# A sort woven into the dense rounds, row gathers in input order, and message products in row tiles

### Which function is being tuned?

```python
# attention layer (twice), loops included in src and dst
xh = (h @ W.T).reshape(N, H, C)
e = leaky_relu(alpha_s[src] + alpha_d[dst], 0.2)
ex = exp(e - segment_max(e, dst)[dst])
alpha = ex / segment_sum(ex, dst)[dst]
h = h + relu(layer_norm(mean_heads(segment_sum(xh[src] * alpha, dst)) + b))
...
x = layernorm(x + h @ out_W.T + out_b)
# message passing (edge_index_t = [src, dst]: sums go to src, states come from dst)
edge_mats = (bond_features @ W_bond + b_bond).reshape(-1, 32, 32)
h = x
for _ in range(4):
    msg = einsum('eij,ej->ei', edge_mats, h[nbr])
    agg = segment_sum(msg, dst, num_segments=n_atoms)
    h = gru_cell(agg, h, W_ih, W_hh, b_ih, b_hh)
x = layernorm(x + h)
```

### Which lines change?

The sort becomes a generator whose operations are handed out, some per dense round, between VectorE's other work; its turns sit in rounds 9 to 22 and its decoding in round 30 and later. The dense loop is unrolled for its first 32 rounds for this. The node rows are gathered by the unsorted lists, from the start, into rows of 65 words (source row, destination row, source number), stored as a table of edges, and then gathered once, by the sorted edge numbers. The first attention layer reads those 65-word rows (ScalarE splits them into the staging tiles, which a DMA did). The flags of the second order move to just ahead of the second layer's logits, and the first layer's scan flags go to another tile than the payload's. In the message product each of the four matmuls reads only the 32 partitions that its block of the weights occupies.

```diff
+XROW = 2 * XF + 1
+TURN0, TURNS, DECODE, AHEAD = 9, 14, 30, 32
+        edge_x = dram("edge_x", (EP, XROW), F32)
-        r1 = sb("r1", T * HF)
+        r1 = sb("r1", T * XROW)
...
             def exchange(width, mirrored):
...
+                sorted_so_far(dve)
                 v.tensor_tensor(olo, lo, hi, ALU.min)
-                chain_dv(dve, v.tensor_tensor(ohi, lo, hi, ALU.max))
+                yield
+                counted(v.tensor_tensor(ohi, lo, hi, ALU.max))
                 cur[0] = 1 - cur[0]
-
-            def turn(sign):
-
-                dve.sem_inc(s_turn, 1)
-                turns[0] += 1
-                dve.wait_ge(s_turned, turns[0])
+                yield
...
+            for n in range(TURNS):
+                sorted_so_far(dve)
+                dve.sem_inc(s_turn, 1)
+                yield "turn"
+                turned(n, turn_sign[:, n // 2, :] if n % 2 == 0 else None)
+                yield
+                for width in [1 << j for j in range(n // 2 + 1 if n % 2 == 0 else 8, 0, -1)]:
+                    yield from exchange(width, False)
...
+                if at_.turn() is not None:
+                    after(pe, n_f3, at_, -3)
+                    sort_turn(pe, at_.turn())
...
                 if at_.has(-2):
                     after(pe, n_h1, at_, -2)
                     after(pe, n_f3, at_, -3)
+                    if at_.turn() is not None:
+                        pe.wait_ge(s_read, at_.turn() + 1)
                     split(2, dv[:, D_WC[1]:D_WC[1] + P], h1b[at_.ring(-2, 2)], n_z3)
...
+                if at_.known:
+                    sort_some(20 if at_.turn() is not None else 2)
                 if at_.has(-3):
                     scaled(at_, -3, two(2), dcol(D_BC[1]), wide(rs3), n_r3, n_f3)
                     shifted(at_, -3, 1, rs3, n_f3, n_a3)
+                if at_.turn() is not None:
+                    assert stop[0] == "turn"
+                    stop[0] = None
+                    sort_some(1)
...
+                if at_.known:
+                    sort_some(6)
...
+                if at_.known:
+                    sort_some(2)
...
+                if at_.known:
+                    sort_some(5 if at_.turn() is not None and at_.turn() % 2 else 3)
...
-                for j in range(2):
-                    t = mm(ps[:, 3 + 2 * r + j, :], lhs, uw4[:, 2 * r + j, :], start=True, stop=True)
-                t.then_inc(mg_mm, 1)
+                for j in range(2 * r, 2 * r + 2):
+                    rows = slice(XF * j, XF * j + XF)
+                    mm(ps[:, 3 + j, :], lhs[rows], uw4[rows, j, :], start=True, stop=True).then_inc(mg_mm, 1)
...
-                dve.wait_ge(mg_mm, w + r + 1)
+                dve.wait_ge(mg_mm, 2 * (w + r) + 2)
...
-            sort_pe(pe)
             dense_pe(pe)
...
-            sort_dve(dve)
+            edge_lists(dve)
             dense_dve(dve)
...
                 val[2](dve)
-                if l == 0:
-                    flags_dve(dve, 1)
-                tile_flags(dve, ns_f)
+                tile_flags(dve, ns_f, (steps0, steps)[l])
...
+            pool.wait_ge(ld_keys, 32)
+            for t in range(T):
+                for d, ends in ((0, src_t), (1, dst_t)):
+                    nc.gpsimd.indirect_dma_start(
+                        rows_x[:, t, d * XF:(d + 1) * XF], None, x, bass.IndirectOffsetOnAxis(ap=ends[:, t:t + 1], axis=0)
+                    ).then_inc((got_even, got_odd)[t // BT % 2], 16)
+                    counts[t // BT % 2] += 16
+                if t == BT:
+                    pool.wait_ge(pay_ready, 1)
+                if t > BT and t % BT == 4:
+                    put_block(t // BT - 1)
+                if t == BT * (EB - 1):
+                    exchange_lists()
+            put_block(EB - 1)
             pool.wait_ge(lists_read, 1)
-            gather(at_step(src_d), src.rearrange("(n o) -> n o", o=1), at_step(idx_d), got_src)
-            pool.wait_ge(got_src, ALL)
-            gather_blocks([(lambda t: xg[:, 0, t, :], x, at_step(src_d)),
-                           (lambda t: xg[:, 1, t, :], x, at_step(key_d))], x_in)
+            pool.wait_ge(put_x, 16 * EB)
+            gather_blocks([(lambda t: rows_x[:, t, :], edge_x, at_step(idx_d))], x_in)
             pool.wait_ge(put_edges, 16)
             gather(lambda t: pay_s[:, t, :], edge_tab, at_step(idx_s), got_pay)
```

More of the change, by code:

```diff
@@ L52 @@
 K_IOTA = 4 * P + 6
-K_EDGE = K_IOTA + 512
+K_EDGE = K_IOTA + P
 K_JUNK = K_EDGE + T
@@ L193, in build @@
                                                                           "lists_read"))
-        got_src, got_pay, put_pay, put_pos, got_pos = (sem(n) for n in ("got_src", "got_pay", "put_pay", "put_pos",
+        put_x, got_pay, put_pay, put_pos, got_pos = (sem(n) for n in ("put_x", "got_pay", "put_pay", "put_pos",
                                                                         "got_pos"))
@@ L211, in build @@
         sc = sem("sc")
-        pw = r1[:, 0:V_END]
+        pw = r2[:, 0:V_END]
         fill = alpha[:, 0:128]
@@ L219, in prep_sp @@
         def prep_sp(sp):
-            sp.dma_start(kc[:], consts).then_inc(ld, 16)
+            sp.dma_start(kc[:, 0:K_EDGE], consts[:, 0:K_EDGE]).then_inc(ld, 16)
+            sp.dma_start(kc[:, K_EDGE:K_END], consts[:, K_IOTA + 512:K_IOTA + 512 + 2 * T]).then_inc(ld, 16)
             sp.dma_start(wt[:], weights).then_inc(ld, 16)
@@ L326, in build, with sorted_so_far, counted @@
         odd = r3[:, 5120:5121]
-        s_turn, s_turned, s_dv = sem("s_turn"), sem("s_turned"), sem("s_dv")
+        s_turn, s_turned, s_read, s_dv = sem("s_turn"), sem("s_turned"), sem("s_read"), sem("s_dv")
+        rows_x = r1[:].rearrange("p (t c) -> p t c", c=XROW)
         n_dv = [0]
-        turns = [0]
-        def chain_dv(dve, ins):
+        def sorted_so_far(dve):
+            dve.wait_ge(s_dv, n_dv[0])
+        def counted(ins):
             ins.then_inc(s_dv, 1)
             n_dv[0] += 1
-            dve.wait_ge(s_dv, n_dv[0])
@@ L336, in sort_start, with edge_lists @@
-        def sort_start(dve):
+        def edge_lists(dve):
             v = nc.vector
-            keyf, mag = lay_f[:, 0:2 * T], lay_g[:, 0:2 * T]
-            edge_i, gray, bit = lay_h[:, 0:T], lay_i[:, 0:P], lay_i[:, P:P + 7 * P // 7]
             dve.wait_ge(ld_keys, 32)
+            v.tensor_copy(rows_x[:, :, 2 * XF].bitcast(I32), src_t)
             v.tensor_copy(pay_si[:, :, 0], src_t)
[L343 to L371, removed]
@@ L373, in sort_dve @@
+            v.tensor_copy(pay_si[:, :, 1], dst_t).then_inc(pay_ready, 1)
         def sort_dve(dve):
             v = nc.vector
-            cur = [1]
+            cur = [0]
             def exchange(width, mirrored):
@@ L394, in turn, with turned @@
+            def turned(n, sign):
                 o = pair[1 - cur[0]].rearrange("p (g c) -> p g c", g=4)
-                i = ps[:, turns[0] % 2, :].rearrange("p (g c) -> p g c", g=4)
+                i = ps[:, 2, :].rearrange("p (g c) -> p g c", g=4)
+                dve.wait_ge(s_turned, n + 1)
                 if sign is None:
-                    chain_dv(dve, v.tensor_copy(o, i))
+                    m = v.tensor_copy(o, i)
                 else:
-                    chain_dv(dve, v.tensor_tensor(o, i, sign.unsqueeze(1).broadcast_to([P, 4, P]), ALU.mult))
+                    m = v.tensor_tensor(o, i, sign.unsqueeze(1).broadcast_to([P, 4, P]), ALU.mult)
+                m.then_inc(s_read, 1)
+                dve.wait_ge(s_read, n + 1)
@@ L400, in turn @@
                 cur[0] = 1 - cur[0]
-            sort_start(dve)
+            keyf, mag = lay_f[:, 0:2 * T], lay_g[:, 0:2 * T]
+            edge_i, gray, bit = lay_h[:, 0:T], lay_i[:, 0:P], lay_i[:, P:2 * P]
+            v.tensor_copy(edge_i, k(K_EDGE, T))
+            yield
+            v.memset(pair[0][:], FAR)
+            yield
+            v.tensor_copy(keyf[:, 0:T], dst_t)
+            yield
+            counted(v.tensor_copy(keyf[:, T:2 * T], src_t))
+            yield
+            sorted_so_far(dve)
@@ new lines, in sort_dve @@
+            v.tensor_single_scalar(lay_i[:, 0:2 * T], keyf, float(MID), ALU.is_lt)
+            yield
+            counted(v.tensor_single_scalar(keyf, keyf, float(MID), ALU.subtract))
+            yield
+            sorted_so_far(dve)
+            counted(v.scalar_tensor_tensor(out=keyf, in0=keyf, scalar=-1.0, in1=keyf, op0=ALU.mult, op1=ALU.max))
+            yield
+            sorted_so_far(dve)
+            counted(v.tensor_single_scalar(mag, keyf, float(LIFT), ALU.add))
+            yield
@@ new lines, in sort_dve @@
+            sorted_so_far(dve)
+            v.tensor_single_scalar(lay_i[:, 0:2 * T], lay_i[:, 0:2 * T], 31, ALU.logical_shift_left)
+            yield
+            counted(v.tensor_single_scalar(mag, mag, IDX_BITS, ALU.logical_shift_left))
+            yield
+            sorted_so_far(dve)
+            counted(v.tensor_tensor(mag, mag, lay_i[:, 0:2 * T], ALU.bitwise_or))
+            yield
```

(169 more changed lines are left out.)

42 lines of the change are left out of this document (15 added, 27 removed).

### Where does the old version spend its time?

One profiled execution on the slowest core, in us unless ns is written; L12 is line 12 of the kernel. 1 busy time (PEld: TensorE's weight loads), 2 busy tenths in 40 slices (PEclk: granted clock), 3 DMA queues, 4 the chain that ended last, 5 costly groups with the idle time before them and its releaser, 6 DMA issues.

```text
span 4862.4 us, 40621 instructions
## 1 busy us (share of the span) xinstructions
PE 3598.8 (74%) x11204; PEld 1889.9 (39%) x11204; DVE 3356.9 (69%) x4040; ACT 1761.6 (36%) x2740; POOL 3164.9 (65%) x3159
## 2 busy tenths in 40 slices
PE   2599999766288762775788888797887898788650
PEld 2244444456143362442343333333443444344330
DVE  6666666318577704997487787698799699789740
ACT  0366666324266610003566666212211311311230
POOL 0477777777377777722777777773774776477276
PEclk9999999758699955557899999898999999899875
DMA  2122333230131152101211111301651452254000
GB/s 61 35 87 96 104 99 107 94 128 6 57 113 59 42 180 87 61 31 56 69 44 46 39 32 30 52 1 34 36 35 42 31 39 36 38 39 37 35 13 12
DMA packets 215437, 272.82 MB, mean 56 GB/s; under 512 B 92932, under 2 KB 148196, under 8 KB 212724
## 3 DMA queue, kind: packets, MB, share of 16 engines
q1 hardware_dynamic: 113700, 218.31, 13.3%
q0 software_dynamic: 101584, 52.75, 12.5%
HBM read 105.87 MB, written 132.84 MB: 49 GB/s over the span
## 4 chain that ended last, share of the span: by engine, by line
POOL 32%; DVE 25%; issue 20%; PE 13%; ACT 6%; DMA 2%; DVEq 1%; ACTq 0%; SPq 0%; POOLq 0%
POOL r L2601 15%; DVE r L1883 6%; POOL nst L2575 4%; POOL h_tab L2583 4%; PE ps L1856 4%; POOL small L2575 4%; POOL out L2583 4%; DVE r L1301 2%; DVE r L1787 2%; DVE r L1764 2%; DVE r L1182 2%; ACT r L1717 1%; ACT r L1700 1%; DVE r L1760 1%; DVE r L385 1%
## 5 line engine op out<-in xcount | busy, mean ns | idle before, releaser
L2601 POOL DMA_INDIRECT r<-agg_tab,small x588 | 570.6, 970 | 362.5 <-issue 192.1
L1856 PE MATMUL ps<-l,stage 128*128 128x512 f32 x1176 | 539.6, 602 | 19.5 <-DVE alpha L1875 19.5
L2575 POOL DMA_INDIRECT r<-x_tab,small x392 | 398.4, 1016 | 129.3 <-issue 127.9
L2601 POOL DMA_INDIRECT r<-x_in,small x392 | 396.7, 1012 | 126.8 <-issue 124.6
L1638 PE MATMUL ps<-r,wt 128*128 128x512 f32 x496 | 281.4, 650 | 140.7 <-ACT r L1709 139.1
L2583 POOL DMA_INDIRECT x_tab<-r,small x196 | 202.5, 1033 | 220.6 <-ACTq L1458 158.8
L1856 PEld LDWEIGHTS ps<-l,stage 128*128 128x128 f32 x1176 | 213.8, 192 | 244.1 <-issue 214.2
L1760 DVE TENSOR_TENSOR r<-r 128x512 f32<-128x512 f32 x248 | 172.0, 694 | 188.5 <-ACT r L1700 187.6
L2583 POOL DMA_INDIRECT h_tab<-r,small x196 | 209.5, 1069 | 132.5 <-ACTq L1451 70.4
L1717 ACT ACTIVATE r<-r,wt 128x512 f32<-128x512 f32 x248 | 179.0, 722 | 310.1 <-DVE r L1787 310.1
L1652 PE MATMUL ps<-r,wt 128*128 128x512 f32 x496 | 275.5, 639 | 21.3 <-DVE r L1770 21.3
(11 more groups left out here) (386 smaller groups left out, 8702.6 us busy)
## 6 DMA issues: line engine op xcount, KB each, us to landing
h_tab<-r SPq DMA_DIRECT2D x49, 512.0 KB, 3.7
r<-x_in SPq DMA_DIRECT2D x49, 256.0 KB, 2.9
x_tab<-stage SPq DMA_DIRECT2D x49, 256.0 KB, 3.7
x1d_tab<-stage SPq DMA_DIRECT2D x49, 256.0 KB, 4.0
stage<-r SPq DMA_DIRECT2D x14, 896.0 KB, 4.8
r<-x1d_tab SPq DMA_DIRECT2D x49, 256.0 KB, 2.6
ht_dram<-r SPq DMA_DIRECT2D x7, 1792.0 KB, 7.7
r<-ht_dram SPq DMA_DIRECT2D x7, 1792.0 KB, 7.5
```

What stands on the lines that cost most here:

```text
L1856: t = mm(ps[:, 3 + 2 * r + j, :], lhs, uw4[:, 2 * r + j, :], start=True, stop=True)
L2575: nc.gpsimd.indirect_dma_start(rows(t), None, table, bass.IndirectOffsetOnAxis(ap=index(t), axis=0)).then_inc(done, 16)
L2601: nc.gpsimd.indirect_dma_start(rows(t), None, table, bass.IndirectOffsetOnAxis(ap=index(t), axis=0)).then_inc((got_even, got_odd)[t // BT ...
```

### What were the times without the change?

| | us |
|---|---|
| Median of 3 runs | 4883.27 (4882.46 to 4884.81) |
| Profiled execution, its own time | 4864.22 |
| Its span | 4862.4 |
| TensorE busy | 3598.8 (74%) |
| VectorE busy | 3356.9 (69%) |
| ScalarE busy | 1761.6 (36%) |
| GpSimd busy | 3164.9 (65%) |
| Mean granted TensorE clock | 0.863 of full speed |

### What happened to the run time?

Run time went down by 3.7%.

| | us |
|---|---|
| Before, median of 4 runs | 4882.86 (4877.14 to 4884.81) |
| After, median of 4 runs | 4698.67 (4697.28 to 4700.55) |
| Ratio | 0.9625 (0.9608 to 0.9642) |
| Span of the profiled execution | 4862.4 before, 4698.7 after |

The medians differ by 184 us, the profiled executions by 163.7 us. The kernel before, measured beside the experiments, had medians of 4866.6 and 4864.6 us; so traces are compared with traces here, and the time of an experiment with the kernel before in its own session.

A forecast was written before the change was run, and what follows sets the result against it. The sort running alone and 784 gathers were taken to bound the front, TensorE the dense rounds, VectorE the message stages. 4883 - 145 (earlier first scan) - 30 (row tiles) = 4708 us; predicted 4705, range 4630 to 4775.

The forecast's parts named there:

- Main cause: Front: 392 of 784 gathers need no sort and start near 15 us; dense rounds start earlier, with sorting on VectorE.
- The dense rounds start 150 us earlier: Front: the dense rounds were to start about 150 us earlier, but get about 125 us of sorting on VectorE.
- The weave costs 60 us: Dense rounds with a sort turn: VectorE's 15 us against TensorE's 14 us were to add 60 us in all.
- The first scan comes at about 1120 us, 145 us earlier: First attention layer: dense ends near 830, some 285 us of stages follow, scan moves from 1266 to about 1120 us.
- The scan's wait for the payload goes: Ahead of the first scan: it no longer needs the payload, so the wait with VectorE idle until 1252 us goes.
- The row tiles bring 30 us: Message stages: shorter message products were to cut VectorE's waits, 42 us and about as much in smaller pieces, by 30 us.
- The strongest rival, an end near 4990 us: Dense rounds stalled 5 us each (+250 us), lower clock delaying three message stages 10 us each (+30); slower given 0.04.

### Why was the prediction right, and which of its steps missed?

The forecast was 4705 us (4630 to 4775), and 4698.67 us was measured. The main mechanism was right, but that the figures lie 6 us apart is luck: errors in opposite directions cancel. The scan of the first layer came 22 us earlier than forecast. The part behind it was to gain 30 us from the row tiles, and lost 3.5. And the sum started from 4883 us, while the trace of the kernel before spans 4862.4: the medians fell by 184 us, the traces by 163.7, and the 20 us between the two are not explained by any stage. The kernel before alone varied by 16 to 18 us from one session to another.

**Main cause: right.** The time went because the dense rounds no longer wait for the sort, which runs in VectorE's free time, while GpSimd fetches rows that need no sort. With the sort run ahead of the dense rounds, and all else kept, the kernel took 4803.3 us instead of 4698.7. With the sort woven, but the first gather held until the lists were sorted, it took 5009.4 us, more than the kernel before (4864.6 beside it): the 784 gathers, 1.40 us each from start to start, then begin at 396.0 us instead of 10.6. Neither half brings the gain alone. In steps: the kernel before took 4866.6 us; 4826.0 with only the first scan's wait for the payload taken away; 4803.3 with the early gathers and the rest of the change too, but the sort ahead of the dense rounds; and 4698.7, in another session, with the sort woven. The weave is the largest step, 105 us, and the early gathers are what makes it pay.

**The dense rounds start 150 us earlier: mis-sized.** They start 128.5 us earlier (first copy at 92.0 instead of 220.5). TensorE's first dense matmul came at 42.7 us instead of 171.0: ahead of it stand some 34 us in which the weights are prepared, and then the load of the first nodes (35.4 to 42.6), and no weaving removes these.

**The weave costs 60 us: mis-sized.** It costs 11.2 us (711.9 instead of 700.7 us between first and last copy; 700.7 again with the sort run ahead). The step added up 15 us of VectorE work for a round with a turn, against 14 us of TensorE work, and took the whole stretch as held by VectorE. In the trace TensorE stays at 122 of 128 us busy in those rounds, and they take 15.0 to 16.0 us instead of 14.6: VectorE had 37 of 100 us free, and the sort went into that.

**The first scan comes at about 1120 us, 145 us earlier: 22 us short.** It came at 1098.9, 167.2 us earlier. Dense ended about 25 us sooner than forecast (last copy at 803.9, forecast end 830); the stages up to the scan took 295 us, where 285 were taken.

**The scan's wait for the payload goes: right.** The stretch from the last dense copy to the scan fell by 49.9 us. On the kernel before, taking away this wait alone moved the scan from 1266.1 to 1215.8 us, and the time by 40.6 us.

**The row tiles bring 30 us: wrong, they bring 1 us in the trace, and no more than about 12.** With full-row products put back the stretch from the first scan to the end is 3600.8 us, with row tiles 3599.8. Within the four message stages the three traces with row tiles (this kernel, and those with the sort run ahead and with the gathers held) take 1045 to 1048 us, and the three with full rows (the kernel before, the same without the scan's wait, and this kernel with full-row products) 1052 to 1053; the stretches between the stages vary by 11 us. In the first message stage VectorE was busy 229.8 of 231.6 us already, so there was next to nothing to gain. In each of the three later ones it waits in every block for products that stand behind gate products (matmuls of the GRU) in TensorE's order. The step took that wait as one for the message products' own length, and put it at 42 us and about as much again in smaller pieces; it is 53.6 us in all.

The row tiles did shorten the products, but a TensorE that does less work was granted less clock: 0.54 of full speed instead of 0.98 in the first stage, and 0.72 instead of 0.99 in the next. One group of that next stage shows both (start us, us, engine, line; L2285, L2286 and L2199 are gate products, L1943 and L1856 message products). In the kernel after:

```profile
3334.94 2.08 PE L2285 MATMUL ps<-nst,wt 128*128 128x512 f32 x2
3336.80 1.56 PE L2286 MATMUL ps<-r,wt 128*128 x2
3338.20 1.02 PE L2285 MATMUL ps<-nst,wt 128*128 128x512 f32 x2
3339.91 0.39 PE L1938 MATMUL ps<-l,stage 128*128 128x128 f32 x2
3340.23 1.14 PE L1943 MATMUL ps<-l,stage 32*128 32x512 f32 x8
3341.56 1.22 DVE L1961 TENSOR_TENSOR alpha<-ps,r 128x1024 f32<-128x1024 f32 x1 [1.65 <-PE ps L1943]
```

and in the kernel before:

```profile
3497.49 1.02 PE L2199 MATMUL ps<-nst,wt 128*128 128x512 f32 x2
3500.92 0.38 PE L1852 MATMUL ps<-l,stage 128*128 128x128 f32 x2
3501.14 3.60 PE L1856 MATMUL ps<-l,stage 128*128 128x512 f32 x8
3503.19 1.23 DVE L1875 TENSOR_TENSOR alpha<-ps,r 128x1024 f32<-128x1024 f32 x1 [1.13 <-PE ps L1856]
3504.90 1.23 DVE L1875 TENSOR_TENSOR r<-ps,r 128x1024 f32<-128x1024 f32 x1 [0.49 <-PE ps L1856]
```

At full clock the eight message matmuls take 1.14 us instead of 3.60. But the first pair of gate products took 2.08 us instead of 1.02, and from its start to the first matmul of the next message group (L1938 and L1852) it is 4.97 us instead of 3.43. VectorE then waits 1.65 us, where it waited 1.13 + 0.49. Over the whole run its waits stayed at 55.5 us. The Trainium skill, in "TensorE: Matmul & The Clock Gate" (the table of "Why this matters for your kernels"), gives 3.07 times for four tiles of 32 rows run together; this trace agrees with 3.60 / 1.14 = 3.2 times at full clock.

**The strongest rival, an end near 4990 us:** it had two parts, every dense round stalled by 5 us through the woven operations, and a lower clock that holds each later message stage up by 10 us. The clock did fall, but these stages took 273.4 to 276.5 us, against 275.7 at full clock, and no round with a turn took more than 16.0 us, where 14.6 is the rule.

What stays open: how much of a gain the lower clock took back in the three later message stages, at most their 55 us of waits; the group above is one of many. Two runs with filler products on TensorE raised the clock (from 0.72 to 0.93 and to 0.88 in the first of these stages), but the fillers delayed the real products and the time rose, to 4776 and 4753 us; so this was not settled.

### What carries over to other kernels?

When one engine queue is long and late (here 784 gathers behind a sort) and another phase is bound by an engine that the sort hardly uses, look for the part of the queue that needs no result of the sort, even if its data then has to be moved once more: here 392 node rows were fetched in input order and permuted afterwards by 196 wider gathers, at the same number of gathers. Weave the serial phase into the free time of its engine in the bound phase, and check both together: the weave alone made this kernel slower. A faster product on an engine that was not the bound bought 1 us here, and its granted clock fell.

### What did the runs show of the hardware?

GpSimd's gathers are not independent of VectorE. Most indirect DMAs of this kernel take 0.94 us of GpSimd (the median of 196); beside the four scans of 6.67 us four of them took 6.3 to 7.3 us, one per scan. The timeline of the kernel before with the payload wait removed (start us, us, engine, line):

```profile
1214.77 0.94 POOL L2575 DMA_INDIRECT nst<-edge_tab,small  x1 [0.30 <-issue]
1215.84 26.44 DVE L1301 TENSOR_TENSOR_SCAN r<-stage,r 128x3136 f32<-128x3136 f32 x4 [3.99 <-SPq L167]
1216.02 7.26 POOL L2575 DMA_INDIRECT nst<-edge_tab,small  x1 [0.30 <-issue]
1223.59 6.28 POOL L2575 DMA_INDIRECT nst<-edge_tab,small  x1 [0.30 <-issue]
1230.18 6.28 POOL L2575 DMA_INDIRECT nst<-edge_tab,small  x1 [0.31 <-issue]
1236.76 6.27 POOL L2575 DMA_INDIRECT nst<-edge_tab,small  x1 [0.30 <-issue]
```

The scans cost the gathers some 22 us there, and this is part of why that kernel won 40.6 us where its scan came 50.3 us earlier: its payload gathers ended at 1284 us instead of 1251. The Trainium skill says in "GPSIMD Engine Reference", section "Specifications", that GpSimd's interfaces to SBUF are shared with VectorE, with contention for VectorE instructions of two SBUF inputs; the scan here has two, and the trace agrees. In the kernel after the scan starts at 1098.9 us, just behind the last payload gather (1097.8), and meets none.

The granted clock fell when only TensorE's own work shrank. With full-row products TensorE was busy 206.7 of 231.2 us in the first message stage, at 0.98 of full speed. With row tiles, and nothing else changed, it was busy 192.0 of 229.7 us, at 0.54.
